# Reordered row loads, values projected ahead of the maxima, and filler matmuls in the tail of a differential-attention layer

## The diff under test

- Row loads: the loads for the maxima are issued three pairs ahead and not two, in front of the placement of maxima; the loads for the exponentials two pairs ahead and not one, behind it. The rows of the second batch are written out in three portions between pairs 0 to 3, and no longer ahead of pair 0.
- Values: all four chunks of `x @ Wv` are projected ahead of the first unit of maxima (two of them between the projections of queries and keys), into banks of `mx`; two chunks are copied by VectorE and two by ScalarE. The remainders of the second batch are taken ahead of the units of maxima.
- Tail: 14 matmuls of a bf16 identity with 512 columns of zeros, into a bank that nobody reads, stand ahead of the turning of the attention, and 10 ahead of `turn_x1(2)`. VectorE's steps around the last group are reordered, and `norm_ffn` is parted in `gate_ffn` and `norm_ffn`. The scaling of `Wo` moves from the start to the tail.

```diff
--- before.py
+++ after.py
@@ -93,8 +93,6 @@
 
 
 EX_BANKS = 3
-
-V_ORDER = (2, 3, 0, 1)
 
 
 def ex_slot(b, i):
@@ -249,7 +247,7 @@
         names = """x_in0 x_in1 wqk_in wv_in w_in small_in bounce_in rms_in
                    ident fills_set fills_in mask_set vpad_set xcol_set
                    xt_done xt_copied_a xt_copied_d proj_done hi_done rest_done mid_done lo_done
-                   v_done v_copied wt_done mu_ready wt_scaled lam_dots lam_exped lam_done rms_done
+                   v_done v_copied_a v_copied_d wt_done mu_ready wt_scaled lam_dots lam_exped lam_done rms_done
                    rows_head rows_b0 rows_b1 qkm_in0 qkm_in1 qke_in0 qke_in1 max_rows_in v_grp_set parts_set
                    max_scored maxed combined max_split max_turned max_copied
                    scored exped masked summed acc_copied acc_turned o_stored
@@ -355,26 +353,37 @@
             load_exp_rows(sp, 0, 0)
             load_max_rows(sp, 1, 1)
             write_parts(sp, 0, slice(HEAD, P), s["rows_b0"])
+            load_exp_rows(sp, 1, 1)
+            load_max_rows(sp, 2, 0)
+            place_maxima(sp, 0, 0, 0)
             fill_rows(1, s["rows_b1"])
-            write_parts(sp, 1, slice(0, P), s["rows_b1"])
-            sp.wait_ge(s["bounce_in"], 16)
-            sp.dma_start(rms_col[:], w_bounce.rearrange("h w -> (h w)").unsqueeze(1)).then_inc(s["rms_in"], 16)
-            place_maxima(sp, 0, 0, 0)
 
             def pair(n, pr, g):
+                if not isinstance(n, int) or n + 3 < NPAIR:
+                    load_max_rows(sp, n + 3, 1 - pr)
+                if not isinstance(n, int) or n + 1 < NPAIR:
+                    place_maxima(sp, n + 1, 1 - pr, g + pr)
                 if not isinstance(n, int) or n + 2 < NPAIR:
-                    load_max_rows(sp, n + 2, pr)
-                if not isinstance(n, int) or n + 1 < NPAIR:
-                    load_exp_rows(sp, n + 1, 1 - pr)
-                    place_maxima(sp, n + 1, 1 - pr, g + pr)
+                    load_exp_rows(sp, n + 2, pr)
 
             def group(g):
                 pair(2 * g, 0, g)
                 pair(2 * g + 1, 1, g)
 
-            group(0)
+            def write_second(part):
+                for w in range(2):
+                    write_part(sp, w, part, 1, slice(0, P), s["rows_b1"])
+
+            pair(0, 0, 0)
+            write_second(0)
             sp.wait_ge(s["rows_b0"], 16 * 2 * len(TERMS))
-            group(1)
+            pair(1, 1, 0)
+            write_second(1)
+            pair(2, 0, 1)
+            write_second(2)
+            pair(3, 1, 1)
+            sp.wait_ge(s["bounce_in"], 16)
+            sp.dma_start(rms_col[:], w_bounce.rearrange("h w -> (h w)").unsqueeze(1)).then_inc(s["rms_in"], 16)
             sp.wait_ge(s["rows_b1"], 16 * (2 + 2 * len(TERMS)))
             with sp.Fori(1, NG // 2 - 1) as i:
                 group(2 * i)
@@ -389,6 +398,10 @@
                     .then_inc(s["out_stored"], 16)
             sp.wait_ge(s["out_stored"], 16 * NCH)
 
+
+        def value_place(ch):
+            b, kb = ch // 2, ch % 2 * 4
+            return v_all[:].rearrange("p (b g k w) -> p b k g w", b=B, g=GPB, k=NB)[:, b, kb:kb + 4]
 
         v_view = v_all[:].rearrange("p (n k h w) -> p n k h w", n=NG, k=NB, h=2)
 
@@ -446,7 +459,8 @@
                     pool.wait_ge(s["summed"], 2 * NQ * (n - 1)).then_inc(s["values_seen"], 1)
                 pool.tensor_copy(v_grp[par][:, :, :, VPAD:VPAD + VW], v_view[:, n]).then_inc(s["v_grp_set"], 1)
 
-            pool.wait_ge(s["v_copied"], NCH)
+            pool.wait_ge(s["v_copied_d"], 2)
+            pool.wait_ge(s["v_copied_a"], 2)
             stage_values(0, 0)
             pool.wait_ge(s["lam_paired"], 2)
 
@@ -613,8 +627,6 @@
 
             def turn_maxima(n, bank):
 
-                if isinstance(n, int) and n == 0:
-                    pe.wait_ge(s["v_copied"], 1)
                 pe.wait_ge(s["max_split"], n + 1)
                 pe.transpose(ex[:, bank, :].bitcast(BF16)[:, 0:P],
                              turn_max[:].rearrange("p e r -> p (e r)"), identb[:]).then_inc(s["max_turned"], 1)
@@ -684,19 +696,15 @@
                 pe.matmul(narrow[m % 4], (wq_sb, wk_sb)[m % 2][:], xT[:, BANK * ch:BANK * (ch + 1)], start=True,
                           stop=True).then_inc(s["proj_done"], 1)
 
-            def project_v(ch, i):
-                if i == 0:
-                    pe.wait_ge(s["wv_in"], 16)
-                    pe.wait_ge(s["rest_done"], 2 * NCH)
-                t = 4 * ch + i
-                valued = pe.matmul(narrow[ch][:, P * i:P * (i + 1)], xT[:, P * t:P * (t + 1)], wv_sb[:], start=True,
-                                   stop=True)
-                if i == 3:
-                    valued.then_inc(s["v_done"], 1)
+            def project_v(ch):
+                pe.wait_ge(s["wv_in"], 16)
+                for t in range(4 * ch, 4 * ch + 4):
+                    last = pe.matmul(wide[ch][:, P * (t % 4):P * (t % 4 + 1)], xT[:, P * t:P * (t + 1)], wv_sb[:],
+                                     start=True, stop=True)
+                last.then_inc(s["v_done"], 1)
 
             def turn_weights():
                 pe.wait_ge(s["w_in"], 16 * 4)
-                pe.wait_ge(s["v_copied"], 2)
                 for i in range(3):
                     last = pe.transpose(acc[:, P * i:P * (i + 1)], wf_sb[:, i, :], identf[:])
                 last.then_inc(s["wt_done"], 1)
@@ -715,27 +723,28 @@
             pe.wait_ge(s["x_in1"], 16)
             turn_x(2)
             turn_x(3)
+            project_v(0)
+            project_v(1)
             for ch in (2, 3):
                 pe.wait_ge(s["xt_copied_d"], ch)
                 project_qk(2 * ch)
                 project_qk(2 * ch + 1)
+            project_v(2)
+            project_v(3)
+            pe.wait_ge(s["v_copied_d"], 2)
 
             pe.wait_ge(s["mask_set"], 2 * SUBS)
             pe.wait_ge(s["parts_set"], 3)
-
-            values = {3 + i: [(V_ORDER[i // 4], i % 4)] for i in range(12)}
-            values[NU + EARLY - 2] = [(V_ORDER[3], 0), (V_ORDER[3], 1)]
-            values[NU + EARLY - 1] = [(V_ORDER[3], 2), (V_ORDER[3], 3)]
             for u in range(NU + EARLY):
+                if u == 1:
+                    pe.wait_ge(s["v_copied_a"], 2)
                 max_unit(0, u // NU, u % NU)
-                for ch, i in values.get(u, []):
-                    project_v(ch, i)
+                if u == 4:
+                    pe.wait_ge(s["rest_done"], 2 * NCH)
+                    turn_weights()
                 if u == NU + 3:
                     turn_maxima(0, 2)
-                if u == NU + 4:
-                    turn_weights()
             pe.wait_ge(s["wt_scaled"], 1)
-            pe.wait_ge(s["v_copied"], NCH)
 
             attn_tiles = attn_n[:].rearrange("p (q b e) -> p b q e", q=NB, b=B)
 
@@ -856,11 +865,18 @@
             sum_burst(NG - 1, 1, 1, NQ - 3)
             sum_burst(NG - 1, 1, 1, NQ - 2)
             sum_burst(NG - 1, 1, 1, NQ - 1)
+            def keep_busy(count):
+                for i in range(count):
+                    pe.matmul(ex[:, 2, :], identb[:], mask_zero[:].rearrange("p c t -> p (c t)"), start=True,
+                              stop=True, skip_group_check=True)
+
             turn_sums(NPAIR + 1, 0, last_acc)
+            keep_busy(14)
             turn_attn(2)
             project(2)
             turn_attn(3)
             project(3)
+            keep_busy(10)
             turn_x1(2)
             ffn_k(2)
             ffn_r(2)
@@ -895,30 +911,32 @@
                 nc.scalar.copy(parts[m % 2][1][:].rearrange("p b t -> p (b t)")[:, BANK * (m // 2):BANK * (m // 2 + 1)],
                                rest[:, m % 4, :]).then_inc(s["mid_done"], 1)
 
-            def copy_values(i):
-                ch = V_ORDER[i]
-                b, kb = ch // 2, ch % 2 * 4
-                act.wait_ge(s["v_done"], i + 1)
-                src = narrow[ch].rearrange("p (k g w) -> p k g w", k=4, g=GPB)
-                dst = v_all[:].rearrange("p (b g k w) -> p b k g w", b=B, g=GPB, k=NB)[:, b, kb:kb + 4]
-                nc.scalar.copy(dst, src).then_inc(s["v_copied"], 1)
+            def copy_values(ch):
+                act.wait_ge(s["v_done"], ch + 1)
+                nc.scalar.copy(value_place(ch), wide[ch].rearrange("p (k g w) -> p k g w", k=4, g=GPB))\
+                    .then_inc(s["v_copied_a"], 1)
 
             act.wait_ge(s["xt_done"], 1)
             nc.scalar.copy(xT[:, 0:BANK], wide[0]).then_inc(s["xt_copied_a"], 1)
-            for b in range(B):
-                high(4 * b)
-                for m in range(4 * b + 1, 4 * b + 4):
-                    high(m)
-                    middle(m - 1)
-                middle(4 * b + 3)
-                if b == 0:
-                    for w, part in ((1, 1), (1, 2), (0, 2)):
-                        write_part(act, w, part, 0, slice(0, HEAD), s["rows_head"])
+            high(0)
+            for m in range(1, 4):
```

(55 more changed lines are left out.)

## What the kernel has to compute

```python
# attention: H = 16 heads of differential attention, d = 4, so 32 softmaxes of 1024 x 1024 for each batch
q = (x @ Wq).reshape(B, S, 2 * H, d).transpose(0, 2, 1, 3) * d ** -0.5
k = (x @ Wk).reshape(B, S, 2 * H, d).transpose(0, 2, 1, 3)
v = (x @ Wv).reshape(B, S, H, 2 * d).transpose(0, 2, 1, 3)
scores = jnp.where(causal_mask, -jnp.inf, jnp.einsum('bhqd,bhkd->bhqk', q, k))
probs = softmax(scores).reshape(B, H, 2, S, S)
attn = jnp.einsum('bhqk,bhkd->bhqd', probs[:, :, 0] - lam * probs[:, :, 1], v)
attn = attn * rsqrt(mean(attn * attn) + RMS_EPS) * rms_w * (1.0 - LAMBDA_INIT)
x = layernorm(x + attn.reshape(B, S, 128) @ Wo)
# channel mixing over x and the x of the token before
xr, xk = mu_r * x + (1 - mu_r) * x_prev, mu_k * x + (1 - mu_k) * x_prev
out = layernorm(x + sigmoid(xr @ W_r.T) * (square(relu(xk @ W_k.T)) @ W_v.T))
```

## Where the time went without the edit

| what | value |
|---|---|
| time, median of 3 runs | 469.9 us (469.86 to 471.97) |
| the profiled execution's own time | 472.3 us |
| its span | 470.6 us |
| granted TensorE clock, mean | 0.932 |
| TensorE busy | 411.2 us (87%) |
| VectorE busy | 400.3 us (85%) |
| ScalarE busy | 351.6 us (75%) |
| GpSimd busy | 224.7 us (48%) |
| share of the chain that ended last: TensorE, DMA, issue, VectorE, SyncE's queue, ScalarE | 36%, 15%, 15%, 12%, 10%, 10% |
| of it the landing of `km<-k_rows` | 14% |

### One profiled run, no edit

The page is one execution under the profiler, slowest core; times in us unless marked ns, Lnnn a source line. Parts: engine busy times, 40 slices in busy tenths (PEclk is TensorE's granted clock), DMA queues, the critical chain, the costliest instruction groups (busy, mean ns, idle before and its releaser), DMA issues.

```text
span 470.6 us, 16533 instructions
## 1 busy us (share of the span) xinstructions
PE 411.2 (87%) x5697; PEld 193.0 (41%) x5697; DVE 400.3 (85%) x563; ACT 351.6 (75%) x734; POOL 224.7 (48%) x514
## 2 busy tenths in 40 slices
PE   5669998999998999999999999999899999999473
PEld 2235443444443443444444443444344444545352
DVE  1688898999999999999999999999999999675625
ACT  2511687888888888888888888888888888886143
POOL 7100122256554656555555555555555555557412
PEclk9855588999999999999999999999999999999777
DMA  5469311111111111111111111111111111000001
GB/s 141 166 221 329 105 48 47 48 47 49 47 49 45 45 45 45 45 45 45 45 45 45 45 45 45 45 45 45 45 45 45 45 47 47 26 3 2 22 24 45
DMA packets 21390, 28.44 MB, mean 60 GB/s; under 512 B 4960, under 2 KB 9952, under 8 KB 21232
## 3 DMA queue, kind: packets, MB, share of 16 engines
q1 hardware_dynamic: 20768, 27.58, 19.4%
q10 hardware_dynamic: 592, 0.46, 0.3%
HBM read 20.39 MB, written 9.47 MB: 63 GB/s over the span
## 4 chain that ended last, share of the span: by engine, by line
PE 36%; issue 15%; DMA 15%; DVE 12%; SPq 10%; ACT 10%; POOL 1%; ACTq 1%; DVEq 1%; POOLq 0%
DMA km<-k_rows 14%; PE acc L665 10%; PE mx L581 9%; ACT e_buf L1011 7%; DVE part_max L1112 7%; SPq L310 5%; PE ex L635 4%; SPq L296 3%; PE mx L590 2%; PE ex L692 1%; SPq L318 1%; DMA x_tok<-in_L_attn_x 1%; DVE turn_max L1125 1%; ACT max_rows L884 1%; PE mx L805 1%
## 5 line engine op out<-in xcount | busy, mean ns | idle before, releaser
L1112 DVE TENSOR_REDUCE part_max<-mx 128x2 f32<-128x1024 f32 (+2 forms) x288 | 340.5, 1214 | 27.1 <-PE mx L590 20.0
L1011 ACT ACTIVATE e_buf<-ex 128x512 f32<-128x512 f32 x576 | 304.8, 601 | 50.1 <-PE ex L635 44.7
L665 PE MATMUL acc<-e_buf,v_grp 128*32 128x256 f32 x2756 | 182.5, 354 | 7.4 <-POOL v_grp L447 2.6
L502 POOL TENSOR_SCALAR_AFFINE_SELECT e_buf<-e_buf 128x256 f32<-128x256 f32 x256 | 100.8, 412 | 166.7 <-ACT e_buf L1011 166.7
L635 PE MATMUL ex<-qe,ke 26*128 26x512 bf16 (+3 forms) x768 | 147.7, 335 | 0.7 <-ACT e_buf L1011 0.5
L581 PE MATMUL mx<-km,qm 29*128 29x128 bf16 (+3 forms) x1280 | 118.2, 272 | 19.9 <-DMA km<-k_rows 10.6
L581 PEld LDWEIGHTS mx<-km,qm 26*128 26x128 bf16 (+1 forms) x1280 | 42.3, 94 | 121.1 <-DVE part_max L1112 59.5
L665 PEld LDWEIGHTS acc<-e_buf,v_grp 128*32 128x32 f32 x2756 | 65.2, 109 | 61.7 <-issue 32.9
L635 PEld LDWEIGHTS ex<-qe,ke 26*128 26x128 bf16 x768 | 46.2, 91 | 22.4 <-ACT e_buf L1011 9.0
L485 POOL TENSOR_TENSOR r_rms<-sq_eps,minus_half 128x16 f32<-128x16 f32 x15 | 43.6, 2909 | 0.1
L590 PE MATMUL mx<-mask,pick 32*128 32x128 bf16 x512 | 26.7, 224 | 0.0
(11 more groups left out here) (137 smaller groups left out, 274.8 us busy)
## 6 DMA issues: line engine op xcount, KB each, us to landing
qm<-q_rows SPq DMA_DIRECT2D x32, 128.0 KB, 2.5
km<-k_rows SPq DMA_DIRECT2D x32, 128.0 KB, 2.6
qe<-q_rows SPq DMA_DIRECT2D x32, 128.0 KB, 2.6
ke<-k_rows SPq DMA_DIRECT2D x32, 128.0 KB, 2.7
q_rows<-part_q SPq DMA_DIRECT2D x6, 256.0 KB, 5.7
k_rows<-part_k SPq DMA_DIRECT2D x6, 256.0 KB, 5.3
q_rows<-part_q SPq DMA_DIRECT2D x6, 192.0 KB
k_rows<-part_k SPq DMA_DIRECT2D x6, 192.0 KB
```

Source lines behind the costliest of these rows:

```text
L502: pool.affine_select(out=e, in_=e, compare_op=ALU.is_ge, fill=0.0, base=0, pattern=[[0, PAIR], [1, P]], channel_multiplier=-1)\
L665: last = pe.matmul(out, v, e, start=first, stop=over, skip_group_check=True)
L1011: nc.scalar.activation(e_buf[:, b, i, :], ex[:, ex_slot(b, i) % EX_BANKS, :], ACT.Exp).then_inc(s["exped"], 1)
L1112: nc.vector.tensor_reduce(target, mx_of(n, pr, m)[:].rearrange("p s (a b) -> p s a b", a=a), AX.X, ALU.max).then_inc(s["maxed"], 1)
```

## A guess before measuring

The prediction took VectorE's reductions of the maxima to bound the steady part. Savings of 12.5 (pairs), 3 (start) and 4 us (tail), some 19.5 us, gave 450.5 us, 8 in 10 between 443 and 458.

## Timing with the edit

Faster: a run takes 5.0% less time than it did.

| | before | after |
|---|---|---|
| median of 4 runs | 470.33 us (469.86 to 471.97) | 448.18 us (445.42 to 448.24) |
| ratio of the times | | 0.9503, 95% interval 0.9463 to 0.9543 |
| the profiled execution, and its span | 472.3 us, 470.6 us | 445.42 us, 443.7 us |
| mean granted clock | 0.932 | 0.960 |

The kernel is 22.2 us faster by the medians. Their quotient is 0.953; the ratio of 0.9503 is taken over two more executions of after (445.35 and 447.93 us), and 0.953 lies within its interval.

A forecast was written before the change was run, and what follows sets the result against it.

The forecast's parts named there:

- three mechanisms: Loads issued ahead in the steady pairs (12 to 13 us), values moved ahead at the start (3 us), fillers in the tail (4 us).
- the term for the start: Start: 16 value matmuls moved from among 17 units of maxima leave the stage to VectorE's reductions, 3 us less.
- the term for the pairs: Steady pairs: the load issued three pairs ahead lands well ahead, saving 0.42 us a pair for 30 pairs, 12 to 13 us.
- the gap: Tail: TensorE's 3.43 us of idle time, which 14 filler matmuls of about 3 us at full clock were said to fit.
- That row: Steady pairs: profile reading of TensorE's wait for km ahead of the masked units, taken as 0.39 us a pair.
- the late load of pair 2: Start: the load for pair 2 goes out only at 48.74 us; counted within the start's 3 us.
- Tail: Tail: fillers nearly halve transposes, projection and half the mixing (1.11, 2.05, 2.05 us); with VectorE's shorter order, 4 us.
- The way to the other side: Tail and pairs: half-clock fillers delay attention's turning 3 us, steady period stays, late writes delay first pairs: about 473 us; slower 0.02.

## Looking back

### Why the prediction was right in its total and wrong in its shares

The prediction was 450.5 us, within 443 to 458 us; measured were 448.18 us against 470.33 us before, 22.2 us less where 19.5 us were forecast. Its three mechanisms were seen, but the term for the start was mis-sized by more than half, the term for the pairs rested on a misread row, and in the tail the fillers did not fit the gap as it said. All three terms were counted too low against the two profiles, whose stages differ by 26.8 us in all; the medians differ by only 22.2 us, since the profiled execution of before is 2.0 us slower than its median and that of after 2.8 us faster. That the total came within 2.3 us of the forecast does not bear out its parts.

**Main cause: one load in a queue in program order.** Before, SyncE issued the rows for the maxima of a pair behind the placement of the maxima of the pair two ahead of it, and they landed a little after TensorE wanted them; VectorE, whose reductions bound the steady pairs, idled 13.7 us in 25 pairs ahead of the masked units. With that one load moved in front, from pair 4 on, and nothing else changed, the kernel took 458.44 us against 471.54 us, VectorE was busy 99.05 us of 100 where it had been 94.97, and the idle time was 2.1 us in 24 pairs. That is 13.3 us (by the ratio of 0.9717, 11.5 to 15.2 us by its interval) of the 22.2. With the whole new order of the queue it was 455.98 us. By the ratios to the kernel before, this order took off 3.2%, the values ahead of the maxima on top of it 1.4%, and the fillers with VectorE's order of the tail 0.4% to 0.9% more.

**Steady pairs: counted 12.5 us, measured 14.9 us between the profiles.** The forecast took 0.42 us a pair for 30 pairs, between VectorE's idle time of 0.55 us and a wait of TensorE of 0.39 us, on the ground that TensorE's own order with ScalarE was nearly as tight. That row was misread: of TensorE's 9.8 us in 25 pairs only 6.8 us ended with the rows, 0.27 us a pair, and the rest with VectorE. TensorE did not bound the pairs: after, its weight loads still waited 18.1 us of 100 for VectorE's reductions. In the middle 21 pairs the period fell from 11.63 to 11.12 us, 0.52 us a pair, nearly the idle time of VectorE (0.55 us, of which 0.09 us is left). So the forecast was 0.1 us a pair too low, but it counted some pairs too many (near the end one took 11.72 us before and after): with 25 loads moved and nothing else, 12.8 us came off in the pairs behind the first two. The rest of the 14.9 us is in good part not a gain of the loads: the second pair took 13.72 us in the profile of before and 11.19 us in that of after, and it took 12.43 us where only later loads had been moved and 11.73 us where only the values had.

**Start: counted 3 us, measured 7.5 us between the profiles.** The forecast priced the value matmuls among the units and named the late load of pair 2, but counted them as one small term. Its own mechanism gives more: it said that 17 reductions of 1.2 us would be left, 20.4 us, and from the first unit of maxima to the first exponential it had taken 28.1 us. After, it took 21.8 us, 6.3 us less. The runs show two obstacles in parallel. With the values ahead but the old queue the first exponential came at 51.0 us and the time was 471.68 us against 471.54 us, no gain that can be measured: TensorE stood 3.72 us for the placed maxima, issued behind the writes of the second batch. With the new queue but the old place of the values it came at 50.8 us, held by the last copy of the values. With both it came at 45.5 us: these last 5 us take both parts. Left out of the sum were also VectorE's remainders, five steps of 0.68 us that stood among its reductions, of which three moved ahead. The other 1.3 us of the 7.5 us lie ahead of the first unit of maxima (24.48 against 23.22 us) and are not shown to be a gain of the change. They are there already in the first projections, which are the same in both kernels: the first two matmuls took 2.05 us and the next two 1.85 us before, against 1.67 and 1.02 us after, where the clock had risen earlier.

**Tail: counted 4 us, measured 4.4 us between the profiles, 2.7 us with a second profile of the changed kernel.** The mechanism held: the fillers ran at full clock, and TensorE's transposes and projection ran in 0.60 and 1.13 us and not in 1.11 and 2.05 us. With the fillers taken out of the changed kernel and nothing else the tail took 35.1 us and not 30.9 us. But the medians with and without them lie only 1.4 us apart, and by the ratios to the kernel before, in two sets of runs of the changed kernel, 0.4% (within the intervals) and 0.8% (beyond them), some 2 to 4 us. A second profile shows one reason: there the clock falls behind the second group of fillers after all, and the mixing runs in 1.77 and 1.92 us. The fillers did not fit the gap, as the forecast said they would: VectorE's shorter order had cut it from 3.43 to 2.31 us, and they take 2.97 us, so the transposes began 0.5 us later than without them. What that order gives to the time was not found: with fillers and order taken out the ratio was 0.9544, with the fillers alone taken out 0.9540, and the tails took 35.6 and 35.1 us. So nearly all of the tail's gain is the fillers'; whether the order is worth more beside them was not measured. The Trainium skill, page "TensorE: Matmul & The Clock Gate", section "Loop structure matters more than you think", says that whether matmuls stay warm is decided by the loops they stand in; this case agrees, as far as the place of the matmuls goes, since the tail's real matmuls were the same in all these kernels, and only what stood in the gaps differed (2.05 against 1.13 us).

**The way to the other side** was that the fillers would run at half clock and hold up the attention by 3 us, that TensorE and ScalarE would keep the steady period where it was, and that the writes put between the first pairs would delay them. The fillers ran at full clock and held it up by 0.5 us, the period fell by 0.52 us, and the writes delayed nothing that shows: from the first exponential on the kernel with the whole new queue was 1.8 us faster than that with the loads moved only from pair 4 on (366.8 against 368.6 us).

### What to carry to other kernels

Where a queue is issued in program order, ask of each load which wait stands ahead of it; a load whose buffer is free long before belongs in front of the wait, and its price is the idle time of the engine that bounds the stage, here nearly in full (0.52 of 0.55 us a pair). Two obstacles that end at the same time must both go: try each alone before you credit either, since the one left turns the gain of the other into a wait. Filler matmuls in a gap can pay though they outlast it a little, when the work behind the gap then runs at the full clock (here 0.5 us lost in front of it, and 4.2 us off the tail in one profile), but look at several executions before you count on it.

### What the runs showed of the hardware

- The same program has more than one course of the clock from execution to execution: the changed kernel gave 445.4 us at a mean granted clock of 0.960, 446.8 to 447.3 us at 0.959, and 448.2 us at 0.956. Fillers do not make the clock certain: in one of the two profiles it fell in the mixing, which began 2.3 us after the end of the second group and ran in 1.77 and 1.92 us. The Trainium skill, page "TensorE: Matmul & The Clock Gate", section "What's actually happening", says of the start of a kernel that how many matmuls run at half clock differs between runs of it; the two profiles of the changed kernel agree (the third and fourth matmul of the projections took 1.02 us in one and 1.37 us in the other), and show it in the tail as well.
- In the kernel without fillers TensorE idled 2.31 us by the trace, and the transposes behind it already ran at half clock (1.07 us for four, against 0.60 us).
